# Splitting the router tail around the attention stage, and waiting once for eight pieces instead of piece by piece

### Which function is being tuned?

```python
# attention block (per sequence): windowed attention with sigmoid scores
x = x + rms_norm(ln(x) + msg(ln(x)) @ wo, norm_scale)      # called x1 below
# mixture of experts on ln(x1), 8 experts, 2 per token, and a shared one
router = xf @ Wg                                           # 8 logits per token
top_logits, idx = jax.lax.top_k(router, 2)
probs = jax.nn.softmax(top_logits, axis=-1)
w = zeros((n, 8)).at[arange(n)[:, None], idx].add(probs)   # gates per token
h = silu(xf @ W1[e]) * (xf @ W2[e])
y = sum_e w[:, e] * (h @ W3[e])  +  (silu(xf @ Ws1) * (xf @ Ws2)) @ Ws3
x = x1 + y
```

### What was edited?

The router tail is cut in two. Its first part (scaling the logits, which frees PSUM bank 6) stays before the attention. Its second part (top 2, sigmoid, gates, four transposes on PE, the store of the gates) moves behind the attention, after the copies of the halo for the next tile and before the output projection. After the loop both parts follow each other as before.

Besides, two places that went piece by piece now wait once. The eight squares of the rms norm on ACT wait for the last of the eight additions on DVE, and the eight sums on PE wait for the last square. The copies for the second layer norm wait for the last piece of x1.

```diff
             if pending_router is not None:
-                pending_router()
-                pending_router = None
+                pending_router[0]()
...
             kbf_free = (ve, ve.n)
 
+            if pending_router is not None:
+                pending_router[1]()
+                pending_router = None
...
-            se_rsq_base = se.n
             for cc in range(NCC):
                 b.op("scalar", lambda e, cc=cc:
                      e.activation(arena_bf[:, cc * 512:(cc + 1) * 512], ln1_32[:, cc * 512:(cc + 1) * 512],
                                   AF.Square),
-                     waits=[(ve, ve_pre_base + cc + 1)],
-                     inc=se)
+                     waits=[(ve, ve_pre)] if cc == 0 else (),
+                     inc=se if cc == NCC - 1 else None)
             se_rsq = se.n
             for cc in range(NCC):
                 b.op("tensor", lambda e, cc=cc:
                      e.matmul(B[4][0:1, :], onesc[:], arena_bf[:, cc * 512:(cc + 1) * 512],
                               start=(cc == 0), stop=(cc == NCC - 1)),
-                     waits=([(se, se_rsq_base + cc + 1)] + ([bank_free[4]] if cc == 0 else [])),
+                     waits=[(se, se_rsq), bank_free[4]] if cc == 0 else (),
                      inc=pe if cc == NCC - 1 else None)
...
                                             ALU.mult, ALU.add),
-                     inc=ve)
+                     inc=ve if cc == NCC - 1 else None)
             ve_x1 = ve.n
-            ve_x1_base = ve_x1 - NCC
...
                 b.op("scalar", lambda e, cc=cc:
                      e.copy(arena_bf[:, cc * 512:(cc + 1) * 512], ln1_32[:, cc * 512:(cc + 1) * 512]),
-                     waits=[(ve, ve_x1_base + cc + 1)])
+                     waits=[(ve, ve_x1)] if cc == 0 else ())
...
                     bank_free[6] = (ve, ve.n)
+
+                def emit2():
+                    nonlocal w_fmt_free
                     b.drain("vector")
...
-                return emit
+                return emit, emit2
...
         if pending_router is not None:
-            pending_router()
+            pending_router[0]()
+            pending_router[1]()
             pending_router = None
```

More of the change, by code:

```diff
@@ L709, in build_program @@
             ve_pre = ve.n
-            ve_pre_base = ve_pre - NCC
             qbf_free = (pe, pe_wo_last)
-            se_rsq_base = se.n
             for cc in range(NCC):
```

### What does the profiler show before the change?

The page is one execution under the profiler, slowest core; times in us unless marked ns, Lnnn a source line. Parts: engine busy times, 40 slices in busy tenths (PEclk is TensorE's granted clock), DMA queues, the critical chain, the costliest instruction groups (busy, mean ns, idle before and its releaser), DMA issues.

```text
span 7135.1 us, 76718 instructions; the slowest of 8 cores (7093.3 to 7135.1 us)
## 1 busy us (share of the span) xinstructions
PE 5811.3 (81%) x27626; PEld 2656.1 (37%) x27626; DVE 1946.4 (27%) x3720; ACT 1134.9 (16%) x2263; POOL 1065.1 (15%) x950
## 2 busy tenths in 40 slices
PE   2565556556637888788889999989999998999999
PEld 0332233223313333333334444434444443444444
DVE  2344434434421112112112222212222222222222
ACT  3322323232210110010011111001111010111010
POOL 0000000000001221122122222122222121222121
PEclk9677666757758999899999999999999999999999
DMA  3000000000045446645431212131212123212111
GB/s 121 32 2 32 30 26 8 32 30 14 7 110 140 108 100 137 152 98 118 122 128 65 82 65 82 77 129 65 82 65 82 65 82 112 82 65 82 67 80 57
DMA packets 96721, 540.82 MB, mean 76 GB/s; under 512 B 8146, under 2 KB 18708, under 8 KB 80996
## 3 DMA queue, kind: packets, MB, share of 16 engines
q1 hardware_dynamic: 24900, 287.19, 10.3%
q0 software_dynamic: 43840, 120.13, 8.9%
q10 hardware_dynamic: 27616, 128.59, 4.8%
HBM read 493.82 MB, written 128.58 MB: 87 GB/s over the span
## 4 chain that ended last, share of the span: by engine, by line
PE 74%; DMA 9%; DVE 7%; ACT 6%; issue 2%; another core or an unknown queue 1%; DVEq 1%; ACTq 0%; SPq 0%; POOL 0%; POOLq 0%
PE B L1126 21%; PE B L1068 21%; PE B L1077 20%; DMA w3b<-w 3%; PE B L403 2%; PE B L697 2%; PE B L469 2%; ACT msg_n L650 2%; PE B L810 1%; DMA out_fm<-y_q 1%; PE B L529 1%; DMA w3b<-ws 1%; PE B L517 1%; DMA x1s<-ln 1%
## 5 line engine op out<-in xcount | busy, mean ns | idle before, releaser
L1068 PE MATMUL B<-ln_q,w1b 128*128 128x512 bf16 x7040 | 1704.4, 386 | 373.9 <-ACT silu_g L1088 159.5
L1077 PE MATMUL B<-ln_q,w2b 128*128 128x512 bf16 x7040 | 1674.8, 381 | 0.0
L1126 PE MATMUL B<-h_w,w3b 128*128 128x512 bf16 x7040 | 1526.0, 379 | 0.0
L1108 POOL TENSOR_TENSOR h_w<-silu_g,b_w 128x512 bf16<-128x512 bf16 x880 | 1013.5, 1153 | 3406.5 <-DVE b_w L1096 2341.7
L1088 ACT ACTIVATE silu_g<-B 128x512 bf16<-128x512 f32 x880 | 524.1, 597 | 4389.7 <-PE B L1077 3462.1
L1068 PEld LDWEIGHTS B<-ln_q,w1b 128*128 128x128 bf16 x7040 | 693.5, 99 | 1235.5 <-issue 435.1
L1096 DVE TENSOR_TENSOR b_w<-B,bcast_sb 128x512 bf16<-128x512 f32 x704 | 487.1, 692 | 2321.7 <-PE B L1077 2080.7
L1077 PEld LDWEIGHTS B<-ln_q,w2b 128*128 128x128 bf16 x7040 | 693.1, 98 | 845.8 <-issue 27.1
L1126 PEld LDWEIGHTS B<-h_w,w3b 128*128 128x128 bf16 x7040 | 688.7, 98 | 830.8
L1134 DVE TENSOR_TENSOR y_q<-B,y_q 128x512 f32<-128x512 f32 x640 | 442.8, 692 | 1071.7 <-PE B L1126 1071.7
L1101 DVE CAST b_w<-B 128x512 bf16<-128x512 f32 x176 | 121.8, 692 | 547.9 <-PE B L1077 520.5
(11 more groups left out here) (151 smaller groups left out, 2848.3 us busy)
## 6 DMA issues: line engine op xcount, KB each, us to landing
w1b<-w1c SPq DMA_DIRECT2D x30, 2816.0 KB, 16.4
w2b<-w2c SPq DMA_DIRECT2D x30, 2816.0 KB, 9.4
w3b<-w3c SPq DMA_DIRECT2D x30, 2816.0 KB, 9.7
w1c<-w1b ACTq DMA_DIRECT2D x10, 2816.0 KB, 16.0
w2c<-w2b ACTq DMA_DIRECT2D x10, 2816.0 KB, 13.6
w3c<-w3b ACTq DMA_DIRECT2D x10, 2816.0 KB, 8.1
w1b<-w POOLq DMA_DIRECT2D x8, 2816.0 KB, 23.1
w2b<-w POOLq DMA_DIRECT2D x8, 2816.0 KB, 48.3
```

The lines of the kernel that those rows point to most:

```text
L1068: e.matmul(gbank[:], w1b[:, w1par * NCC * HE + cc * HE + hc * 128: w1par * NCC * HE + cc * HE + hc * 128 + 128], ln2_q[:, lq + cc * QT + t ...
L1077: e.matmul(bbank[:], w2b[:, cc * HE + hc * 128: cc * HE + hc * 128 + 128], ln2_q[:, lq + cc * QT + tb * TB: lq + cc * QT + tb * TB + TB], ...
L1108: e.tensor_tensor(h_w[:, tb * NHC * 512 + hc * 512: tb * NHC * 512 + (hc + 1) * 512], silu_g[:, sl * 512:(sl + 1) * 512], b_w[:, sl * 512: ...
L1126: e.matmul(yb[:], w3b[:, hc * 1024 + fc * 128: hc * 1024 + fc * 128 + 128], h_w[:, tb * NHC * 512 + hc * 512: tb * NHC * 512 + (hc + 1) * ...
```

### How long did it take before?

| | |
|---|---|
| two timed runs | 7127.96 and 7922.25 us (median 7525.1) |
| the profiled execution | 7136.74 us; span of its slowest core 7135.1 us |
| the eight cores | 7093.3 to 7135.1 us, mean granted clock 0.884 to 0.887 |
| busy in the span | PE 81%, DVE 27%, ACT 16%, POOL 15% |
| fifth tile: v projection, 1151.5 to 1165.4 us | granted PE clock 1.00 |
| router tail, 1165.4 to 1178.3 us | PE busy 3.90 of 12.90 us, clock 0.58 |
| rest of the first attention block, 1178.3 to 1190.9 us | clock 0.50 |
| output projection, 1246.8 to 1263.7 us | PE busy 16.87 of 16.90 us, clock 0.82 |

### Did it help?

New time over old: 1.005, so close to no change.

The changed kernel takes 1.005 times as long as the kernel before, with a 95% interval of 1.0028 to 1.0072: about 36 us more (20 to 51). The medians, 7374.08 and 7343.1 us, contain executions of a disturbed state of the chip; the ratio compares undisturbed ones, the fastest of which took 7160.43 and 7127.96 us.

The account below looks back on a forecast made before the run. The prediction put all of the effect in the first phase, where a tile is a chain through PE, DVE and ACT and no engine is full. 48 us lost against 39 us saved made 9 us more, 7137 us, between 7105 and 7170.

Parts of the forecast that it names:

- the single waits: Rms norm behind the output projection: squares and sums that follow the last addition cost about 6 us a tile, 48 us.
- the move: Router tail's second part put behind the attention: saves some 5.5 us in each of seven tiles, 39 us.
- allowance of 1.5 to 3 us for the sums: Rms norm, each tile: eight sums instead of one follow, 1.5 to 3 us more.
- 8 us saved in front of the attention: Before the scores, seven tiles: 9.0 us PE idle and 0.5 us transposes go, 1.3 us table load stays; about 8 us.
- a higher clock in the first block: First attention block, seven tiles: PE enters at clock 1.00 instead of 0.50, estimated to save 4 us.
- 6.5 us lost behind the attention: Before the output projection, seven tiles: PE waits for the unhidden chain after the halo copies, about 6.5 us lost.
- a clock that lasts, through more of the attention and for the late sums: Attention and rms norm sums: PE stays at the higher clock, giving 7105 us; no separate chance stated.
- The copies for the second layer norm: Second layer norm: the copies already wait for the stores of x1, so their changed wait costs nothing.

### Why the prediction had the direction and not the size

The prediction was that the kernel would be 9 us slower; it became about 36 us slower (1.005 times, 1.0028 to 1.0072): the single waits cost 55 us, and the move gives back only 20. That the direction was right owes something to luck. It was the difference of two large terms, 48 us lost and 39 us gained, and both errors lay on the slow side.

**The main cause of the slowdown: the single waits of the rms norm, 55 us.** Before, ACT squared a piece while PE worked on the next pieces of the output projection. When PE was through with the projection, it added up the first seven squares while DVE and ACT dealt with the last piece; only one square and one sum were left after the last addition. With one wait for all eight additions and one for all eight squares, PE's projection, ACT's squares and PE's sums come one after the other: ACT needs 4.26 us for the eight squares, PE stands still for 5.41 us, and the eight sums take 3.57 us. With these two waits alone, put into the kernel before, the stretch from the output projection to the broadcast grew from 182.5 to 237.5 us over eight tiles, and the kernel took 1.0066 times as long (1.0029 to 1.0102). With the sums alone put back in step in the changed kernel, the stretch fell by 26.1 us. The prediction had this term as 48 us, 6 us a tile where 6.9 were measured: its mechanism was right, and its allowance of 1.5 to 3 us for the sums was too low. They cost 3.3 us: the granted clock went to 0.50 while PE idled behind the squares, and the sums start 0.43 us apart, where they started 0.21 us apart before, at 1.00.

**The move of the router's second part gives back 20 us, not 39.** With the move alone the seven tiles took 647.9 us from the v projection to the output projection, where the kernel before took 668.5. The prediction had counted 8 us saved in front of the attention, 4 us from a higher clock in the first block, and 6.5 us lost behind the attention, in each of seven tiles. The first and the last of these were right. In front of the attention PE had idled 9.0 us behind a chain of small DVE and ACT operations, plus 0.5 us of transposes, and that is gone, less 1.28 us for the sigmoid table, which the sigmoids of the first scores now wait for. Behind the attention the same chain is no better hidden, since PE, in order, has the transposes ahead of the output projection: 6.5 us were forecast there, and the output projection starts 6.5 us later against the last halo copy (0.15 us ahead of it before, 6.34 us behind it after).

**The step that failed: "PE would also enter the attention at the granted clock of 1.00", worth 4 us in the first block.** PE does enter at 1.00, but this was worth 1.1 us: 16 scores in 2.7 us instead of 3.8. The estimate was drawn from a stretch of the first tile in which eight scores took 0.54 us, and that stretch differs in two ways.

- It has no halo products (products with the last keys of the tile before). In the first block of all other tiles a product with 128 columns of weights and one with 64, the halo product, take turns. At a clock of 1.00 such a pair took 0.33 us, while products of one kind follow each other after 0.055 us. When the first block was put in order, own products first, its sixteen scores took 2.06 us at 1.00 (0.72 us of it a wait for the last piece of v) and 1.95 us at 0.50, instead of 2.7 and 3.7 us, and each tile became 2.3 us shorter. So the price of the scores is set by the turn-taking as much as by the clock. The turn-taking cost about 0.2 us a pair at full clock (0.33 us against two times 0.055). The Trainium skill has a rule that may stand behind this, in "TensorEngine Tiling (Array Packing)", section Key Properties: "Changing tiling mode (not just tile) drains the TensorE". By that page, section Available Configurations, 64 rows by 128 columns and 64 by 64 are two configurations. The price in the trace fits such a drain, but no run here shows in which configuration a product ran.
- The stretch is the second eight heads of its block, and the clock there was still at 1.00; in the seven other tiles it is not. PE waits 3.66 us there for sigmoids and masks, the clock is at 0.50 when that wait and the products with v are over, and the second half's scores take 3.7 us as before the change. A shorter gap did not help: with the sigmoid table loaded early it was 2.38 us, and the second scores still ran at 0.50. What differs is how late they come. In all tiles and cores of the seven kernels the clock had fallen at the latest 5.9 us after the end of the v projection. The second scores start 7.6 us after it in the seven tiles of the changed kernel (6.3 us with the table loaded early), but 4.8 us after it in the first tile, where it is a draw whether the clock has fallen: their starts spread over 0.40 us in seven of the eight cores of the kernel before and over 0.72 us in the eighth. In the changed kernel, where the same instructions of the first tile stand untouched, it is four cores and four; the slowest core, whose rows were read, is one of the slow four and took 0.96 us instead of 0.54.

The 2.9 us a tile that were missing in the first block, seven times, and the 0.9 us a tile that the waits cost in excess, eight times, make 27 us: the distance between 9 and 36. The prediction had named a clock that lasts, through more of the attention and for the late sums, as its way to a faster kernel; at both places the clock fell to 0.50 instead.

**What was right besides.** The copies for the second layer norm gained and lost nothing: before and after, ACT reaches them only when the stores of x1 let it go (the idle time ahead of them ends with those stores, 22.59 and 23.32 us), and the stretch from the broadcast to the router's products took 290.6 us in eight tiles before and 290.0 us after.

**What stays open.** The timed intervals are about 0.4 to 1.2% wide, so that they alone do not tell 47 from 55 us, or 25 from 20; these sizes rest on the stretches of one profiled execution of each kernel, in which the eight cores lie within 10 us of each other and tiles repeat within 0.4 us before the output projection. From the output projection on the stretch spreads by 1.5 us from tile to tile in the kernel before (21.95 to 23.49 us), with the moment at which the clock comes back to 1.00 during the output projection. What decides that moment was not tried, though it is worth several microseconds: with the sigmoid table loaded early, an edit that does not touch this stretch, it took 225.7 us in eight tiles where the changed kernel took 237.7 (228.6 and 234.2 us as means of the eight cores).

### What carries over to other kernels?

A wait per piece between three engines is a pipeline, however many semaphore steps it takes: before eight waits are made one, look for the row that shows seven of eight pieces running under another engine's work, and price the change as the whole of both following stages, with PE's sums at the clock that PE is left with (0.50 here, after 5.4 us without a product). Moving a chain of small operations gains little by itself when the last of it is a PE instruction in front of the next big product: of the 9.5 us that left the front of the attention, 6.5 came back behind it. The chain must stand where PE has other work in its order; no run here tried such a place. And before a duration is carried from one stretch to another, compare the rows' shapes and their neighbours: eight equal products do not price sixteen that take turns in shape.

### What did the runs show of the hardware?

Products of two weight widths in turn cost far more than the same products in order: 16 scores in turn took 2.7 us at 2.4 GHz and 3.7 us at 1.2 GHz, in order 1.3 us (without the wait for v) and 1.95 us. The order saves more here (1.4 and 1.75 us) than the clock does (1.0 us in turn, 0.6 in order).

The granted clock falls at no fixed place of the program. After the same v projection it was still 1.00 in the second eight scores of the first tile on seven of eight cores in one execution, and on four of eight in another with the same instructions; in the fifth tile it fell during the scores, before a gap of 2.4 us, in one kernel, and was still 1.00 throughout a gap of 3.6 us in another. The scores did not hold it, and the gap behind them did not decide: it had fallen at the latest 5.9 us after the end of the v projection in every tile and core of the seven kernels, whether PE went on with scores or stood idle for 9 us as in the kernel before. In "TensorE: Matmul & The Clock Gate", section "What's actually happening", the Trainium skill says that the window in which the activity is judged is free-running and doesn't reset when a kernel starts, so that the point of a change varies. The spread over the cores fits that; no run here shows that it is the reason. So a stretch at 1.00 in one tile of one core can be a draw, and a forecast needs more than one of them.
